# Local attention: the band mask of the row maxima added by TensorE in PSUM, the maxima taken by a plain max operation

### Which function is being tuned?

```python
# per head; w = n // 128 query tiles; each sees its own key tile and the one before it
sim = einsum('bhwid,bhwjd->bhwij', bq * 8.0, bk)       # 128 queries x 256 keys per tile
mask = (i < j) | (i > j + 128) | (j == -1)             # j == -1: no key tile before the first
sim = where(mask, -finfo.max, sim)
out = einsum('bhwij,bhwjd->bhwid', softmax(sim), bv)
```

### Which lines change?

The masked reduction (subtract the mask, take the minimum, write the masked tile) of each query tile and head is replaced. TensorE first writes a band mask for both query tiles of a unit into each bank, as a 128x512 matmul of the bf16 identity with a bf16 mask tile, and the scores accumulate onto it. DVE then takes one negated plain maximum over 2 x 256 columns per head, and signals each head separately. The mask for n = 0 also hides the absent key tile before the first; for n = 1 it is the tile that the key scores already use. The waits of `scores2` stay ahead of the mask matmuls. `masked2`, the output tile of the old operation, goes away.

```diff
@@ -68,6 +68,7 @@
         low_bf = sb("low_bf", [P, P], BF16)
         upp_bf = sb("upp_bf", [P, P], BF16)
         mask_t2 = sb("mask_t2", [P, 4, P], BF16)
+        mask_s2 = sb("mask_s2", [P, 4, P], BF16)
         ones64 = sb("ones64", [P, 64])
         ones = sb("ones", [P, P])
 
@@ -128,7 +129,6 @@
                                             for n in range(4))
         plain_x, shifted_x = (stack[:, 2 * n * T:2 * (n + 1) * T].rearrange("p (s q) -> p s q", s=2) for n in range(2))
         w1_low = stack[:, 18 * T:18 * T + KD * 2 * HID].rearrange("p (k n) -> p k n", k=KD)
-        masked2 = stack[:, 16 * T:18 * T].rearrange("p (n c) -> p n c", n=4)
 
 
         scratch = sb("scratch", [P, 24 * T])
@@ -655,6 +655,7 @@
             e.tensor_copy(upp_bf[:, :], square[:, 2, :])
             for n in range(4):
                 e.tensor_copy(mask_t2[:, n, :], square[:, 1 + n % 2, :])
+                e.tensor_copy(mask_s2[:, n, :], square[:, (2, 3, 1, 2)[n], :])
 
             e.tensor_tensor(wqkv1[:, :, D:2 * D], wqkv1[:, :, D:2 * D],
                             x_res[:, 0:1, :].to_broadcast([P, KD, D]), ALU.mult).then_inc(s_silu, setup_step())
@@ -879,16 +880,10 @@
 
                     def maxima2(pair, n):
                         e.wait_ge(s_s2, at(i, s_s2, l * H2 + 2 * pair + n + 1))
-                        e.memset(wait_word[:, :], 0.0)
                         for a in range(2):
-                            for it in (2 * n, 2 * n + 1):
-                                w = P if it == 0 else 2 * P
-                                c = (it % 2) * 2 * P
-                                ins = e.tensor_tensor_reduce(masked2[:, 2 * a + it % 2, 0:w], bank[2 + a][:, c:c + w],
-                                                             square[:, 3 - w // P:3, :].rearrange("p s c -> p (s c)"),
-                                                             -1.0, -NEG, ALU.add, ALU.min,
-                                                             neg_max2[:, 2 * pair + a, it:it + 1])
-                            ins.then_inc(s_m2, 1)
+                            e.tensor_reduce(neg_max2[:, 2 * pair + a, 2 * n:2 * n + 2],
+                                            bank[2 + a][:, :].rearrange("p (t w) -> p t w", t=2), AX_X, ALU.max,
+                                            negate=True).then_inc(s_m2, 1)
 
                     def norm2(pair, n, cols):
 
@@ -1226,13 +1221,16 @@
                             e.wait_ge(s_m2, at(i, s_m2, l * 2 * H2 + (2 * pair + n) * 2))
                         else:
                             e.wait_ge(s_v2, at(i, s_v2, l * NT + 2))
+                        for a in range(2):
+                            e.matmul(bank[2 + a][:, :], ident_bf[:, :], (mask_s2, mask_t2)[n][:, :, :], start=True, stop=False,
+                                     skip_group_check=True)
                         for it in (2 * n, 2 * n + 1):
                             k = slice(max(it - 1, 0) * P, (it + 1) * P)
                             c = (it % 2) * 2 * P
                             for a in range(2):
                                 ins = e.matmul(bank[2 + a][:, c:c + k.stop - k.start],
                                                q2_high[half(a), pair, it * P:(it + 1) * P], k2_high[half(a), pair, k],
-                                               start=(it % 2 == 0), stop=(it % 2 == 1), skip_group_check=True)
+                                               start=False, stop=(it % 2 == 1), skip_group_check=True)
                         ins.then_inc(s_s2, 1)
 
                     def key_scores2(pair, n):
```

### What did one profiled run look like?

The page is one execution under the profiler, slowest core; times in us unless marked ns, Lnnn a source line. Parts: engine busy times, 40 slices in busy tenths (PEclk is TensorE's granted clock), DMA queues, the critical chain, the costliest instruction groups (busy, mean ns, idle before and its releaser), DMA issues.

```text
span 2654.0 us, 39461 instructions
## 1 busy us (share of the span) xinstructions
PE 2302.0 (87%) x13038; PEld 1424.2 (54%) x13038; DVE 1559.4 (59%) x4440; ACT 987.1 (37%) x3452; POOL 756.5 (29%) x622
## 2 busy tenths in 40 slices
PE   4888899798997989879898898988899788997988
PEld 3446564465644646446564565545565465644655
DVE  3556565565555565565664666557665565655655
ACT  0442325434253242532434433443324424254241
POOL 1232223323233232231422423223322322232232
PEclk8899899898998989989899898999999998998989
DMA  5100111001100002001020011100101001110011
GB/s 169 59 14 19 56 38 36 25 9 56 47 27 24 30 35 73 1 24 40 25 73 1 25 40 40 57 1 31 58 17 57 25 9 56 38 36 25 16 49 56
DMA packets 54686, 100.70 MB, mean 38 GB/s; under 512 B 11486, under 2 KB 45232, under 8 KB 52152
## 3 DMA queue, kind: packets, MB, share of 16 engines
q1 hardware_dynamic: 54456, 97.84, 10.9%
HBM read 90.79 MB, written 7.04 MB: 37 GB/s over the span
## 4 chain that ended last, share of the span: by engine, by line
PE 37%; issue 32%; DVE 18%; POOL 8%; ACT 3%; SPq 1%; POOLq 0%; DVEq 0%; DMA 0%; ACTq 0%
PE bank L1359 7%; PE bank L1290 4%; DVE scratch L897 4%; PE bank L1260 4%; PE bank L1377 4%; PE bank L1194 3%; POOL diag L431 3%; PE bank L1303 2%; DVE scratch L863 2%; PE bank L1248 2%; DVE scratch L861 2%; POOL scratch L431 2%; PE bank L1274 2%; POOL rnorm L421 2%; PE bank L1253 2%
## 5 line engine op out<-in xcount | busy, mean ns | idle before, releaser
L431 POOL TENSOR_TENSOR diag<-square,neg_max 128x512 bf16<-128x512 f32 x192 | 195.9, 1042 | 575.7 <-DVE neg_max L887 429.8
L421 POOL TENSOR_TENSOR rnorm<-ssq,half_power 128x8 f32<-128x8 f32 x128 | 236.9, 1864 | 389.0 <-ACT scratch L580 388.6
L780 DVE CUSTOM_DVE_ANT_0 scratch<-bank,near 128x512 f32<-128x512 f32 (+3 forms) x512 | 227.0, 486 | 140.2 <-issue 140.2
L556 ACT ACTIVATE scratch<-bank,key_bias 128x256 f32<-128x256 f32 (+3 forms) x512 | 240.3, 524 | 166.5 <-PE bank L1105 159.9
L897 DVE RECIPROCAL scratch<-bank 128x512 f32<-128x512 f32 (+1 forms) x80 | 217.3, 2716 | 139.2 <-PE bank L1290 139.2
L598 ACT ACTIVATE scratch<-bank 128x512 f32<-128x512 f32 (+1 forms) x256 | 125.3, 541 | 455.4 <-PE bank L1260 455.4
L580 ACT ACTIVATE scratch<-bank 128x64 f32<-128x64 f32 x1024 | 211.7, 264 | 136.9 <-PE bank L1194 81.8
L1194 PE MATMUL bank<-wqkv,hT 128*128 128x512 f32 x512 | 241.1, 632 | 15.1 <-ACT hT L566 15.1
L1359 PE MATMUL bank<-stack,w_high 128*128 128x512 f32 (+1 forms) x768 | 227.4, 412 | 0.0
L580 ACT ACTIVATION_READ_ACCUMULATOR scratch<-bank 128x1 f32 x1024 | 209.1, 249 | 0.0
L1377 PE MATMUL bank<-w,scratch 128*128 128x256 f32 (+1 forms) x768 | 190.4, 394 | 0.0
(11 more groups left out here) (187 smaller groups left out, 4368.6 us busy)
## 6 DMA issues: line engine op xcount, KB each, us to landing
wqkv<-in_L_ffn_wqkv_dram SPq DMA_DIRECT2D x17, 1536.0 KB, 6.5
w<-w_scratch SPq DMA_DIRECT2D x16, 1364.0 KB, 6.0
w<-in_L_ffn_w_dram SPq DMA_DIRECT2D x17, 640.0 KB
wo<-in_L_ffn_wo_dram SPq DMA_DIRECT2D x17, 512.0 KB, 4.0
y<-in_L_attn_x_dram SPq DMA_DIRECT2D x9, 512.0 KB, 4.8
mod_row<-mod_scratch SPq DMA_DIRECT2D x8, 512.0 KB, 4.3
x_res<-in_L_attn_x_dram SPq DMA_DIRECT2D x8, 512.0 KB, 4.0
out_dram<-x_res SPq DMA_DIRECT2D x8, 512.0 KB, 3.3
```

What stands on the lines that cost most here:

```text
L421: return e.tensor_tensor(dst, src, half_power[:, 0:width], ALU.pow)
L431: return e.tensor_tensor(dst.rearrange("p (t c) -> p t c", t=NT), square[:, 0:1, :].to_broadcast([P, NT, P]), values.rearrange("p (t o) -> ...
L556: e.activation(probs1[:, kt % 2, 2 * pair + a, 0:w], bank[((2, 3), (4, 7))[unit % 2][a]][:, 0:w], ACT.Exp, scale=SLOPE[h], bias=key_bias[: ...
L780: e.tensor_tensor_reduce(masked1[:, 2 * (it % 2) + a, 0:w], bank[score_bank(g, pair, it) + a][:, 0:w], near[:, NEAR[it]:NEAR[it + 1]], -1. ...
```

### What were the times without the change?

| what | number |
|---|---|
| median of three runs | 2646.22 us |
| the profiled execution's own time; its span | 2655.88 us; 2654.0 us |
| mean granted TensorE clock | 0.93 |
| TensorE matmul, VectorE, ScalarE, GpSimd busy | 87%, 59%, 37%, 29% of the span |
| the masked maxima (line 887, 512 of them) | 168.8 us busy, mean 386 ns, idle before them 35.6 us |
| their scores (line 1233, 512 matmuls) | 77.3 us busy, 86.1 us idle before them, 73.4 of it until maxima of line 887 |
| the mask matmuls of the key scores (line 1248, 256) | 99.0 us busy, mean 387 ns (pipelined) |

### What was expected?

It set TensorE's unhidden mask matmuls behind waits, 1.8 us per pass, against a clock returning earlier and 0.2 us from DVE: net 0 to +0.4 us per pass, some 4 us in all. It predicted 2650 us, range 2628 to 2680.

### Faster or slower?

The kernel needs nearly the same time, 0.48% more.

The kernel after takes 2660.13 us (median of 6 runs, 2658.42 to 2660.84), the one before 2648.04 us in the same rounds (2636.69 to 2655.43): 12.1 us more, a ratio of 1.0048 with a 95% interval of 1.0026 to 1.0070. The profiled execution took 2660.84 us, its span is 2658.9 us, and the mean granted clock rose from 0.93 to 0.944.

The account below looks back on a forecast made before the run.

Parts of the forecast that it names:

- The plain maxima give DVE little.: Local attention maxima on DVE: about 0.25 us gained in a unit with four full tiles, nothing in the other.
- The masks cost about 1.8 us a pass on the path: Mask matmuls ahead of the scores on TensorE: those not hidden at first pair and around the reciprocal, about 1.8 us per pass.
- The clock returns before the first key scores, whose 4 us then take 2.: Added matmuls fill much of TensorE's idle stretch; likelier than not full clock returns before these key scores, 4 us becoming 2.
- The sum.: Local attention pass: clock gain plus 0.2 us from DVE nearly cancels 1.8 us of masks; net 0 to +0.4 us per pass.
- a clock that returns no earlier: Strongest way to the slow side: no clock gain in the local attention, 16 times 1.8 us added, 2675 us.

### Why was the prediction right: the size held, one of its two reasons did not?

It said 2650 us, 2628 to 2680, with no change over 0.5% as the likeliest; measured were 2660.13 us and a ratio of 1.0048 (1.0026 to 1.0070), which lies within 0.5% only just, with an interval that reaches past it. The main cause of the 12 us: 256 mask matmuls stand on TensorE's path in the 16 passes of the local attention, and only a part of their cost came back, as TensorE's clock no longer falls to half in the middle of a pass. The masks added alone, with the old masked reduction kept, took 2660.78 us, as much as the whole change. In the profiled executions the passes took 53.51 us, against 51.77 us in those of before whose clock did not fall later on: 1.7 us a pass, 28 us in all. So about 16 us came back; that is worked out, 28 less 12.

- *The plain maxima give DVE little.* Right, and it was less than estimated. The gain was put at 0.25 us in a unit (two query tiles of a pair of heads) with four full tiles, and at nothing in the other. Two plain maxima took 1.29 us, four masked ones 1.46 us in the first kind of unit and 1.19 us in the other, so one gains 0.17 us and the other loses 0.09. With the masks in both kernels the exchange of the reduction was worth 0.12 us a pass. The Trainium skill, page "VectorE: DVE Perf Modes", section "The perf-mode tier table (the rule you actually need)", lists `tensor_reduce` at its basic rate only, whatever the operand; the trace agrees, with 684 ns for 512 columns of a bank, just what the elementwise subtraction from a bank took (689 ns).
- *The masks cost about 1.8 us a pass on the path: 0.8 to 1.0 at the first pair, 0.43 ahead of the reciprocal, 0.43 and a little behind it, with 0.2 us back from DVE.* Right in size, and in the first layer in place. Against passes of before in which the clock did not fall later, the first-layer passes grew by 1.0, 0.3 and 0.6 us at these places (8.20 to 9.21 us until the first key scores; 10.75 to 11.04 from the second key scores until the reciprocal; 26.93 to 27.55 from there to the end), 1.9 us in all. Those of the second layer grew by 1.6 us, but by 0.8 and 0.7 us until the first and the second key scores, and by 0.1 us from there to the end.
- *The clock returns before the first key scores, whose 4 us then take 2.* This step failed. In the first layer it did return, at 1168.5 us in the pass traced, but TensorE then waited again for maxima and diagonals (1.39 and 0.67 us), the clock fell at 1172.0, and 3.3 of the 5.3 us from the first to the second key scores still ran at half clock (4.4 of 5.3 before). In the second layer half clock lasted as long as before until the first key scores (8.7 us) and longer behind them (4.5 of 5.8 us, before 4.0 of 5.1). Only with every mask matmul issued twice was the clock at 1.00 through those key scores, in 15 of 16 passes, and the stretch then took 4.30 instead of 5.54 us.
- *The sum.* It does not come out as written: 2 us from the clock and 0.2 from DVE against 1.8 make a pass 0.4 us shorter, about 2640 us, and not 0 to 0.4 us longer. The 2650 us are rather a middle between that and the 2675 us of a clock that returns no earlier.
- *What gave the time back instead.* Before, 8 of the 16 passes had another stretch of half clock further on, after TensorE had idled 1.12 and 0.98 us (in one such pass) for the maxima and diagonals of the second pair, or 1.49 us for the maxima after the first reciprocal; these cost 1.33 us per mean pass, 21 us in the profiled execution. In the changed kernel those waits are shorter (at most 0.71, 0.54 and 1.03 us) and no pass loses its clock there. That these waits matter is shown by filling the second and the third of them in the old kernel with eight dummy matmuls a pass: 2640.01 us against 2649.93, ratio 0.9969 (0.9944 to 0.9994), and no such stretch in any pass. Against that kernel, whose passes don't lose their clock there either, the change is 20 us slower. So by whole runs the steadier clock is worth 10 us and the change without that gain costs 20; the 28 us above count the passes alone, and in the profiled executions the filled kernel took 8 us more than the old one outside them.

The Trainium skill, page "TensorE: Matmul & The Clock Gate", section "HAM oscillation — how this bites in real kernels", tells of a kernel whose waits for DMA between bursts of matmuls make the chip put TensorE back to half rate, so that the next burst starts slowly. The traces agree in kind, at other and shorter waits: in one pass of the kernel before, waits of 1.12 and 0.98 us were followed by half clock from 538.5 to 541.9 us, and the twelve key-score matmuls there took 1.34 instead of 0.98 us. In another, 0.92 and 0.98 us were followed by no fall.

So an offset was foreseen, but not where it came from. That the time landed in the range is right reckoning for the masks and partly luck for the clock: the gain that was counted on failed, and one that was not thought of took its place. The 21 us (1.3 us a pass) are those of one execution. The median of the kernel before lies 6 to 8 us under that execution, so the change regains less than 21 us against it. The mean granted clocks on record go with this: 0.935 in the three fastest of 25 runs of the kernel before (2635.07 to 2639.87 us), 0.930 in the profiled one (2655.88), 0.928 in the slowest (2664.86). Why the clock fell in some passes of the old kernel and not in others is open.

### What carries over to other kernels?

Work moved from a waiting engine to TensorE is paid where TensorE follows a wait, at half clock twice, even if the engine was idle just before; here at most 0.17 us of DVE in a unit was bought with 0.43 us of TensorE behind the same wait. Before pricing such a move, look at the granted clock window by window: a matmul that fills a wait can pay for itself through the clock alone, and dummy matmuls ahead of a wait test that in one run. Take the reference passes for a price from undisturbed ones, since a mean over passes with and without a fall hides both sums.

### What did the runs show of the hardware that was not expected?

- Adding work made the kernel faster: eight dummy 512-column matmuls per pass, in waits, took 10 us off 2650 us, and the scatter of the runs was 6 us in 10, where it had been 30 us in 25.
- The clock can fall again soon after it came back: in one pass of the changed kernel the windows show 0.50 until 1168.5, 1.00 until 1172.0, 0.50 until 1175.4 and 1.00 from there.
- The same code loses its clock in some passes of one execution and not in others: in the kernel before it fell in the second pair in seven of 16, all with 1.10 to 1.16 us of waiting for the maxima, where the nine others waited 0.78 to 1.09 us.
- With the mask matmuls doubled, the output projection of the first attention, which was not touched, ran at half clock and took 5.80 instead of 3.73 us on the chain; the stretch from a second-layer pass to the next sequence took 2.6 us more than with the change in six of seven cases.
